# A small vision tower on eight cores: transposes of attention probabilities in 64-query pairs, a copy moved to VectorE, routing weights spread through DRAM, one block

## The chip, the cores and the metric

One Trainium2 chip, all 8 cores (two dies of four). The time is the device time of the slowest core in microseconds (us). Cores 0 to 3 work on the first batch item, 4 to 7 on the second. Every core computes the whole 1024-token tower for its item, apart from the last attention and the last expert layer, where it handles only its own quarter of the tokens. The cores exchange nothing.

## The reference

The input is (2, 64, 128, 64): batch, channels, time, series. Everything is float32. After a tokenizer (windowed DFT and a projection) there are 1024 tokens of width 64, and then

```python
h = tok(x)
h = h + softmax(ln(h) W ln(h)^T / 8) ln(h)                  # L0 attention, one head
h = h + sum over the top 2 of 16 experts of SwiGLU(ln(h))   # L0 experts, hidden width 128
h = h + ln2(scale * softmax(q k^T + bias[j - i]) v proj)    # L1 attention, relative bias
h = h + (t + sum over the top 2 of 8 experts), t = ln(h)    # L1 experts, GELU
h = h + encoder(ln(h))                                      # L2: 4 layers of linear attention and MLP
h = h + top 2 of 6 experts (ln(h))                          # L2 experts
h = h + 8-head attention (ln(h))                            # L3, own 256 queries
h = h + shared MLP + top 2 of 4 experts (ln(h))             # L3, own 256 tokens
```

Each `ln` is a layer norm without affine part. The routing weights of a token are two numbers, all others zero.

## The kernel before, in words

The program is a row of stages, each a function that opens its own block (`nc.Block()`). A block holds one instruction stream for each engine; inside it the engines meet only at semaphores, which the program counts by name (`tw.counter`). At a block's end all engines meet at a barrier. There are 17 blocks. Tokens lie as `h` [128 partitions, 8 tiles, 64].

**Norm stage** (`norm_stage`, L493; class `Norm`, L364). VectorE takes statistics of each half of the tokens (L416), adds epsilon (L425) and centres them (L439), GpSimd takes the power -1/2 (L432, about 1.05 us a half), VectorE scales (L470), TensorE transposes into PSUM banks (L569), and ScalarE (L551) and VectorE (L535) copy the two halves out as `xt`. The first half's statistics and root are often taken in the stage before (`begin`, L382; `begin_root`, L387). TensorE issues three times three products on idle data into bank 1 to keep its clock up (`keep_warm`, L473 and L236): three at once, three after the first half's statistics, three after the second's, before the transposes.

**Attention** (`attention_stage`, L590). A unit is 128 queries against 1024 keys: 8 units in the first and second attention, 16 in the last (4 pairs of heads, 2 query tiles, 2 heads). At step i TensorE makes the scores of unit i (two products of 64 rows, L649, each two passes in fp32), then transposes unit i-2 (L664, 8 instructions into banks 4 and 5), then a part of the value products of an earlier group of 4 units (L682). VectorE takes the maximum (L758 and L761) or, in the second attention, adds the bias strips and takes the maximum in one (L748, L752). ScalarE takes the exponential (L723). The transposed probabilities are copied out of bank 4 by VectorE (L771) and out of bank 5 by ScalarE (L712); in the second attention ScalarE makes both copies (L710, L712). TensorE waits for the copy of each bank before it writes that bank again.

**Router** (class `Router`, L1123). VectorE finds the top two experts and their weights in a chain of 11 steps (14 with a second softmax), each over two halves (`choose`, L1283). Its last two steps split the weights into a rounded part and the rest (L1384, L1389), since they are used by a product in a reduced format (float32r, one pass). TensorE turns the table (L1240), and VectorE (L1393) and ScalarE (L1269) copy it out as `ct`. In ScalarE's queue four activations of expert products stand ahead of that copy (`beside_turn`, L1431). GpSimd fills the selector matrix (L1277).

**L0 experts** (`swiglu_experts_stage`, L1632). Tokens are in pairs, 64 rows each. For each expert e: a product of selector and `ct` spreads its weights over all rows (L1672); VectorE multiplies the tokens by them (L1714); TensorE makes the weighted hidden product (`weighted_products`, L1442), VectorE multiplies it by the activated other one (L1724), TensorE adds the result into Y (L1688). TensorE's order in loop step e is:

```python
            for e in range(E0):
                if e + 2 < E0:
                    spread_over_rows(e + 2)
                if ups.ahead < e + ups.ahead < E0:
                    ups.products(pe, e + ups.ahead)
                if e + 1 < E0:
                    ups.weighted_products(pe, e + 1)
                pe.wait_ge(hid_ready.sem, hid_ready(e + 1))
```

SyncE's queue of this stage (L1652) loads the later weights and the bias strips of the second attention (4 MB). GpSimd waits for the weights before it takes the next norm's first root (L1662).

**Other expert stages** (`pair_experts_stage`, L1744, and `own_experts_stage`, L1882) spread with one-pass products and stay as they are inside. **Encoder** (`encoder_layers_stage`, L2014): its transposes of keys (L2384) and its query products (L2445) are the other places with 64-row operands; its last copies (L2299) leave `h`. **Store** (L2730) is a block of its own.

## Time and profile before

| | |
|---|---|
| median of 3 runs | 394.85 us (392.68 to 415.85) |
| the profiled execution | 394.68 us, span of its slowest core (6) 392.8 us |
| spans of the cores | 384.8 (core 4) to 392.8 us (core 6) |
| mean granted TensorE clock | 0.990 (core 4) to 0.965 (core 6) |
| bias strips, 4 MB | 20.6 us from issue to landing |

Stages of core 6, from the first instruction to the end of the last one that the next stage needs, in us from the span's start:

| stage | from | to |
|---|---|---|
| tokenizer | 0.7 | 20.63 |
| norm | 20.93 | 25.24 |
| L0 attention | 25.54 | 58.49 |
| norm and router | 58.81 | 68.58 |
| L0 experts | 68.83 | 122.61 (GpSimd to 123.17) |
| norm | 123.49 | 127.02 |
| L1 attention | 127.31 | 163.17 |
| norm and router (first normalised rows at 164.86, first transpose at 166.36) | 163.46 | 175.05 |
| L1 experts | 175.65 | 187.13 (GpSimd to 187.68) |
| encoder | 187.99 | 283.54 (GpSimd to 283.90) |
| norm and router (ScalarE's table load 1.28, with the activation behind it 1.5) | 284.21 | 297.42 |
| L2 experts | 297.68 | 312.84 (GpSimd to 313.38) |
| norm | 313.70 | 317.11 |
| L3 attention | 317.40 | 375.20 |
| norm and router | 375.52 | 383.59 |
| L3 experts | 383.86 | 390.59 |
| store | 390.87 | 392.8 |

A line of the timeline says when something starts, how long it is busy, on which engine, at which line, and how often it was merged; PEld is TensorE's weight load, which overlaps the products. In brackets stands the idle time of the engine ahead of it and what ended it. The end of a product is modelled, so products are best compared from start to start.

### The profile page before, as it was taken

The numbers are of one execution on the slowest core, as the hardware profiler recorded it, in microseconds if no ns is written. First come the engines' busy times: TensorE is split into PE (matmuls) and PEld (weight loads), VectorE is DVE, ScalarE is ACT, GpSimd is POOL, SyncE is SP. The second block draws the span as 40 slices with busy tenths as digits, with TensorE's granted clock in tenths as the row PEclk, the third lists the DMA queues.
The fourth block names the chain that finished last, engine by engine and source line by source line (L and its number), as shares of the span: only waits on it lengthen the run. The fifth ranks groups of instructions, "written<-read, shape, count | busy, mean of one in ns | idle before, by whom it ended". The sixth has DMA issues, their size and how long they took to land. (4 is left out here: it accounts for less than half of the span.)

```text
span 392.8 us, 5655 instructions; the slowest of 8 cores (384.8 to 392.8 us)
## 1 busy us (share of the span) xinstructions
PE 343.6 (87%) x2101; PEld 199.3 (51%) x2101; DVE 208.5 (53%) x602; ACT 165.1 (42%) x307; POOL 53.5 (14%) x77
## 2 busy tenths in 40 slices
PE   5878998999997999589788897998798889999985
PEld 4734554333324456444565665766554455555652
DVE  1056727655565852665654537447344368666242
ACT  1116716233311894150556554365553137555321
POOL 0020023000002020500522112222200110000120
PEclk9998999999999999899999688699999999999999
DMA  7992000891000000100000000000000000000000
GB/s 177 224 248 97 2 3 1 189 397 57 0 2 1 0 2 0 53 3 0 2 1 2 0 3 0 2 0 2 0 1 2 0 0 3 0 2 0 2 1 8
DMA packets 4391, 14.56 MB, mean 37 GB/s; under 512 B 910, under 2 KB 3342, under 8 KB 3852
## 3 DMA queue, kind: packets, MB, share of 16 engines
q1 hardware_dynamic: 4364, 14.20, 13.6%
q8 instruction: 17, 0.28, 0.3%
q14 instruction: 10, 0.08, 0.1%
HBM read 14.13 MB, written 0.07 MB: 36 GB/s over the span
## 5 line engine op out<-in xcount | busy, mean ns | idle before, releaser
L236 PE MATMUL ps<-idle 128*128 128x512 f32 x167 | 54.4, 454 | 12.0 <-PEq L616 5.3
L432 POOL TENSOR_TENSOR ln_rstd<-ln_widened,minus_half 128x4 f32<-128x4 f32 (+1 forms) x31 | 31.9, 1036 | 201.9 <-DVE ln_widened L425 201.9
L236 PEld LDWEIGHTS ps<-idle 128*128 128x128 f32 x167 | 32.4, 207 | 23.5 <-issue 13.8
L664 PEld LDWEIGHTS ps<-w_full,a_prob 128*128 128x128 f32 x256 | 28.2, 143 | 22.8 <-issue 11.9
L758 DVE TENSOR_REDUCE a_raw_max<-ps 128x1 f32<-128x1024 f32 x24 | 29.4, 1224 | 16.7 <-PE ps L649 16.3
L664 PE MATMUL ps<-w_full,a_prob 128*128 128x128 f32 x256 | 35.6, 283 | 1.0 <-ACT a_prob L723 0.3
L682 PE MATMUL ps<-a_prob_t,xn 128*64 128x256 f32 x256 | 32.9, 388 | 0.2 <-issue 0.2
L649 PE MATMUL ps<-xt,a_q 64*128 64x512 f32 x96 | 27.5, 654 | 3.1 <-ACT a_prob L723 3.0
L712 ACT COPY a_prob_t<-ps 128x512 f32<-128x512 f32 x32 | 18.9, 590 | 25.3 <-PE ps L664 25.3
L723 ACT ACTIVATE a_prob<-ps,a_nmax 128x1024 f32<-128x1024 f32 x24 | 26.9, 1120 | 4.7 <-DVE a_nmax L761 4.6
L1468 ACT ACTIVATE x_silus<-ps 128x1024 f32<-128x1024 f32 x16 | 16.1, 1022 | 30.0 <-PE ps L1442 30.0
L1724 DVE TENSOR_TENSOR x_hid<-x_silus,ps 128x1024 f32<-128x1024 f32 x16 | 19.5, 1221 | 16.4 <-PE ps L1442 15.1
L682 PEld LDWEIGHTS ps<-a_prob_t,xn 128*64 128x64 f32 x256 | 16.4, 136 | 9.9 <-issue 3.5
L771 DVE COPY a_prob_t<-ps 128x512 f32<-128x512 f32 x24 | 16.4, 683 | 4.3 <-PE ps L664 4.3
L1442 PE MATMUL ps<-xt,early 64*128 64x512 f32 x64 | 17.6, 636 | 0.5 <-ACT x_silus L1468 0.5
L1688 PE MATMUL ps<-x_hid,w_full 128*64 128x512 f32 x64 | 17.3, 618 | 0.4 <-DVE x_hid L1724 0.4
L1442 PE MATMUL ps<-x_xs,early 64*128 64x512 f32 x64 | 16.9, 605 | 0.0
L820 POOL TENSOR_TENSOR h<-h,a_y 128x128 f32<-128x128 f32 x12 | 5.5, 456 | 74.8 <-DVE a_y L801 74.3
L1856 DVE TENSOR_TENSOR xp_hid<-xp_a,ps 128x1024 f32<-128x1024 f32 x7 | 8.5, 1220 | 9.7 <-PE ps L1776 9.6
L1714 DVE TENSOR_TENSOR x_xs<-xt,ps 128x512 f32<-128x512 f32 x16 | 11.0, 687 | 4.0 <-PE ps L1672 3.7
L649 PEld LDWEIGHTS ps<-xt,a_q 64*128 64x128 f32 x96 | 7.6, 188 | 10.9 <-issue 5.4
L2243 ACT ACTIVATE xt<-ps,w_full 128x256 f32<-128x256 f32 x12 | 6.8, 564 | 14.2 <-PE ps L2338 13.8
(248 smaller groups left out, 553.1 us busy)
## 6 DMA issues: line engine op xcount, KB each, us to landing
bias_strips<-in_toeplitz SPq DMA_DIRECT2D x1, 4096.0 KB, 20.6
w_full<-in_full SPq DMA_DIRECT2D x1, 2109.0 KB, 23.0
early<-in_early SPq DMA_DIRECT2D x2, 1028.0 KB, 15.8
mid<-in_mid SPq DMA_DIRECT2D x2, 866.0 KB, 8.4
series<-in_x SPq DMA_DIRECT2D x4, 256.0 KB, 8.4
series<-in_x SPq DMA_DIRECT2D x2, 320.0 KB, 6.1
qk_rows<-in_qk SPq DMA_DIRECT2D x1, 512.0 KB, 4.6
series<-in_x SPq DMA_DIRECT2D x2, 192.0 KB, 8.5
```

The source lines that it names most:

```text
L236: self.nc.tensor.matmul(self.ps[:, bank, :], self.idle[:, 0:P], self.idle[:, :], start=True, stop=True)
L432: pool.tensor_tensor(self.rstd[:, t], self.widened[:, t], self.tw.minus_half[:, t], ALU.pow)\
L649: mm = nc.tensor.matmul(ps[:, S_BANK + 2 * (i % 2) + r, :], query(g, j, nt)[row], keys[row, :], start=True, stop=True)
L664: mm = nc.tensor.transpose(ps[:, T_BANK + half, k * P:(k + 1) * P], prob[:, u % 2, (4 * half + k) * P:(4 * half + k + 1) * P], tw.w("ident"))
L682: mm = nc.tensor.matmul(ps[64 * j:64 * j + 64, O_BANK + g % 2, 0:Q], value(members[j], 2 * (w % 4) + w // 4), prob_t[:, g % 2, j, w, :], s ...
L712: nc.scalar.copy(prob_t[:, g % 2, j, 4:8, nt * P:(nt + 1) * P], ps[:, T_BANK + 1, :].rearrange("p (a b) -> p a b", a=4)).then_inc(pt_secon ...
L723: nc.scalar.activation(prob[:, i % 2, :], source, ACT.Exp, bias=nmax[:, i:i + 1], scale=scale, accum_out=total[:, g, nt, j:j + 1]).then_in ...
L758: nc.vector.tensor_reduce(raw_max[:, i:i + 1], source, AX.X, ALU.max, negate=True)\
L771: nc.vector.tensor_copy(prob_t[:, g % 2, j, 0:4, nt * P:(nt + 1) * P], ps[:, T_BANK, :].rearrange("p (a b) -> p a b", a=4)).then_inc(pt_fi ...
L1442: mm = nc.tensor.matmul(tw.ps[:, bank + r, :], tw.early[row, first:first + H0], tokens[row, :], start=True, stop=True)
L1688: mm = nc.tensor.matmul(ps[D * r:D * r + D, Y, :], tw.w("l0_w3")[:, e * D:(e + 1) * D], hid[:, e % 2, r * BANK:(r + 1) * BANK], start=(e = ...
L1724: nc.vector.tensor_tensor(hid[:, e % 2, :], silus[:, e % ups.buffers, :], tw_banks(tw, ups.second_bank(e)), ALU.mult)\
```

## The change

1. **Transposes.** Each unit's probabilities are transposed in 16 instructions, 64 queries by 128 keys each, the lower and upper 64 queries in turn, the lower into bank 4 and the upper into bank 5. A bank then holds all 1024 keys of 64 queries. Both copies can be taken when all are done, and TensorE waits for both before the next unit's. In all three attentions VectorE copies bank 4 and ScalarE bank 5.
2. **Weights through DRAM.** In the L0 experts only the experts 0 to 2 are spread by a product, now in plain fp32 (two passes); the split of the weights into two parts and its two router steps are gone there. For the other 13, SyncE writes `ct` (256 KB) to DRAM, waits for it, and reads each expert's two rows back, each to 64 partitions (26 DMAs of 128 KB), ahead of the loads of later weights and strips.
3. **One block.** All stages add to one block. In place of the 16 barriers between them there are waits for what is needed: on each half of `h` ahead of its statistics, on `xt` ahead of an attention's products, on both copies of `ct` and on the selectors. The norm behind the encoder puts its idle products into bank 3 and waits for the encoder's copies before its transposes. Two tiles (`qk_rows`, `table`) are now kept for the whole program.

```diff
+    def wait_turned(self, pe):
+
+        first, last = self.counter("ln_xt_copied"), self.counter("ln_xt_last")
+        pe.wait_ge(first.sem, first(0))
+        pe.wait_ge(last.sem, last(0))
+
+    def wait_weights(self, engine):
+
+        first, second = self.counter("rt_first_kept"), self.counter("rt_second_kept")
+        engine.wait_ge(first.sem, first(0))
+        engine.wait_ge(second.sem, second(0))
...
-        block = ctx.enter_context(nc.Block())
+        block = tw.block
...
         for b in range(self.begun, self.halves):
+            wait_rows(dve, b)
             self.tile_moments(dve, x, b, b_first + b)
...
-            norm.keep_warm(pe, IDLE, 0, warm, True)
+            norm.keep_warm(pe, idle, 0, warm, True)
             for i in range(H):
+                if left:
+                    pe.wait_ge(left.sem, left(i - 1))
...
-                    for half in range(2):
-                        if u >= 1:
-                            copied = pt_second if half else pt_first
-                            pe.wait_ge(copied.sem, copied(u))
-                        for k in range(4):
-                            mm = nc.tensor.transpose(ps[:, T_BANK + half, k * P:(k + 1) * P],
-                                                     prob[:, u % 2, (4 * half + k) * P:(4 * half + k + 1) * P],
-                                                     tw.w("ident"))
-                        mm.then_inc(p_turned.sem, 1)
+                    if u >= 1:
+                        pe.wait_ge(pt_first.sem, pt_first(u))
+                        pe.wait_ge(pt_second.sem, pt_second(u))
+                    for k in range(NT):
+                        for half in range(2):
+                            mm = nc.tensor.transpose(ps[:, T_BANK + half, k * D:(k + 1) * D],
+                                                     prob[rows_of(half), u % 2, k * P:(k + 1) * P], tw.w("ident")[rows_of(half), rows_of(half)])
+                            if k == NT - 1:
+                                mm.then_inc(p_turned.sem, 1)
...
-                    if bias_strips is not None:
-
-                        nc.scalar.copy(prob_t[:, g % 2, j, 0:4, nt * P:(nt + 1) * P],
-                                       ps[:, T_BANK, :].rearrange("p (a b) -> p a b", a=4)).then_inc(pt_first.sem, 1)
-                    nc.scalar.copy(prob_t[:, g % 2, j, 4:8, nt * P:(nt + 1) * P],
-                                   ps[:, T_BANK + 1, :].rearrange("p (a b) -> p a b", a=4)).then_inc(pt_second.sem, 1)
+                    nc.scalar.copy(prob_t[:, g % 2, j, :, nt * P + D:(nt + 1) * P],
+                                   ps[:, T_BANK + 1, :].rearrange("p (a b) -> p a b", a=NT)).then_inc(pt_second.sem, 1)
...
-                if bias_strips is None and 2 <= i < U + 2:
+                if 2 <= i < U + 2:
...
-        self.LAST = 14 if second_softmax else 11
+        self.LAST = 14 if second_softmax else 9 if paired else 11
...
+            tw.wait_weights(sp)
+            sp.dma_start(tw.spread_rows, tw.ct[:, :]).then_inc(weights_out, 16)
+            sp.wait_ge(weights_out, 16)
+            for e in range(BY_PRODUCT, E0):
+                for r in range(2):
+                    sp.dma_start(rows[D * r:D * r + D, e - BY_PRODUCT, :],
+                                 tw.spread_rows[D * r + e:D * r + e + 1, :].to_broadcast([D, BANK]))\
+                        .then_inc(spread_landed[e], 16)
...
-                if e + 2 < E0:
+                if e + 2 < BY_PRODUCT:
                     spread_over_rows(e + 2)
...
-                dve.wait_ge(spread.sem, spread(e + 1))
                 if e >= 2:
                     dve.wait_ge(up2.sem, up2(e - 1))
-                nc.vector.tensor_tensor(xs[:, e % 2, :], tw.xt[:, :], ps[:, SPREAD, :], ALU.mult).then_inc(scaled.sem, 1)
+                if e < BY_PRODUCT:
+                    dve.wait_ge(spread.sem, spread(e + 1))
+                    weights = ps[:, SPREAD, :]
+                else:
+
+                    dve.wait_ge(spread_landed[e], 32)
+                    weights = rows[:, e - BY_PRODUCT, :]
+                nc.vector.tensor_tensor(xs[:, e % 2, :], tw.xt[:, :], weights, ALU.mult).then_inc(scaled.sem, 1)
...
-            tw.ct = tw.sb("ct0", [P, BANK], F32R, ctx=l0)
-            tw.sel128 = tw.sb("sel128", [P, E0 * 2, D], F32R, ctx=l0)
+            tw.ct = tw.sb("ct0", [P, BANK], ctx=l0)
+            tw.sel128 = tw.sb("sel128", [P, BY_PRODUCT * 2, D], ctx=l0)
```

## Rows read from the trace of the kernel before

**Rows 1.** Timeline of the L3 attention, one unit, TensorE
```profile
345.44 1.09 PE L664 MATMUL ps<-w_full,a_prob 128*128 128x128 f32 x8
...
346.47 1.08 PE L682 MATMUL ps<-a_prob_t,xn 128*64 128x256 f32 x8
...
347.48 1.13 PE L649 MATMUL ps<-xt,a_q 64*128 64x512 f32 x4
...
348.54 1.09 PE L664 MATMUL ps<-w_full,a_prob 128*128 128x128 f32 x8
```
**Rows 2.** Timeline of the L0 experts, one expert
```profile
97.83 0.50 PE L1672 MATMUL ps<-ct,sel 128*128 128x512 f32 x1
98.26 0.30 PEld L1442 LDWEIGHTS ps<-xt,early 64*128 64x128 f32 x4 [0.25 <-issue]
...
100.36 1.22 DVE L1724 TENSOR_TENSOR x_hid<-x_silus,ps 128x1024 f32<-128x1024 f32 x1 [1.30 <-PE ps L1442]
101.19 0.19 PEld L1672 LDWEIGHTS ps<-ct,sel 128*128 128x128 f32 x1 [0.81 <-issue]
```
**Rows 3.** Timeline of the first encoder layer, TensorE
```profile
199.40 1.12 PE L2445 MATMUL ps<-en_cw,en_qt 64*128 64x64 f32 x16
200.35 1.11 PE L2569 MATMUL ps<-qk_rows 64*128 64x128 f32 x16
...
194.96 0.46 PE L2384 MATMUL ps<-w_full,en_ek 64*128 64x64 f32 x4
195.35 0.71 PE L2356 MATMUL ps<-x,w_full 128*128 128x128 f32 x4
```
**Rows 4.** Timeline of the L0 attention, VectorE
```profile
35.59 1.22 DVE L758 TENSOR_REDUCE a_raw_max<-ps 128x1 f32<-128x1024 f32 x1 [1.10 <-PE ps L649]
...
37.67 1.23 DVE L758 TENSOR_REDUCE a_raw_max<-ps 128x1 f32<-128x1024 f32 x1
...
39.00 0.68 DVE L771 COPY a_prob_t<-ps 128x512 f32<-128x512 f32 x1
...
39.92 1.23 DVE L758 TENSOR_REDUCE a_raw_max<-ps 128x1 f32<-128x1024 f32 x1 [0.24 <-PE ps L649]
```
**Rows 5.** Timeline of the L1 attention, TensorE's transposes of two units
```profile
138.07 1.09 PE L664 MATMUL ps<-w_full,a_prob 128*128 128x128 f32 x8
...
140.15 1.09 PE L664 MATMUL ps<-w_full,a_prob 128*128 128x128 f32 x8
```
**Rows 6.** Timeline, end of the first router and expert 1's value-out product
```profile
68.21 0.37 ACT L1269 CAST ct<-ps 128x256 fp32r<-128x256 f32 x1
...
76.67 1.08 PE L1688 MATMUL ps<-x_hid,w_full 128*64 128x512 f32 x4
```
**Rows 7.** DMAs: one issue from the timeline, then sizes and us to landing
```profile
68.83 1.11 SPq L1656 DMA_DIRECT2D mid<-in_mid  x2
...
qk_rows<-in_qk SPq DMA_DIRECT2D x1, 512.0 KB, 4.6
...
out_h<-h SPq DMA_DIRECT2D x1, 64.0 KB, 1.6
```
**Rows 8.** Timeline at the boundaries behind the L0 attention and the L0 experts
```profile
57.50 0.99 POOL L820 TENSOR_TENSOR h<-h,a_y 128x128 f32<-128x128 f32 x2
...
58.84 0.50 DVE L416 BATCH_NORM_STATS2 ln_moments<-h 128x6 f32<-128x128 f32 x2 [1.42 <-PEq L616]
...
122.11 1.06 POOL L432 TENSOR_TENSOR ln_rstd<-ln_widened,minus_half 128x4 f32<-128x4 f32 x1 [58.79 <-DVE ln_widened L425]
122.20 0.41 DVE L1736 TENSOR_TENSOR h<-h,ps 128x256 f32<-128x256 f32 x1
...
123.52 0.50 DVE L416 BATCH_NORM_STATS2 ln_moments<-h 128x6 f32<-128x128 f32 x2 [0.91 <-PEq L1646]
```
**Rows 9.** Timeline behind the L1 attention and behind the encoder
```profile
163.50 3.49 PE L236 MATMUL ps<-idle 128*128 128x512 f32 x9 [4.30 <-PEq L616]
...
284.25 2.31 PE L236 MATMUL ps<-idle 128*128 128x512 f32 x9 [2.17 <-PEq L2098]
284.31 0.76 DVE L470 TENSOR_TENSOR xn<-ln_xc,ln_rstd 128x256 f32<-128x256 f32 x2 [1.18 <-PEq L2098]
```

More of the change, by code:

```diff
@@ L490, in passed, with norm_stage @@
             s.passed(halves)
-def norm_stage(tw, src, affine=None, keep=None, router=None, load=None, norm=None, warm=3, own=False):
+def norm_stage(tw, src, wait_rows, affine=None, keep=None, router=None, load=None, norm=None, warm=3, own=False, idle=1, left=None):
     nc = tw.nc
     turned, xt_copied, xt_last = tw.counter("ln_turned"), tw.counter("ln_xt_copied"), tw.counter("ln_xt_last")
-    IDLE = 1
     with ExitStack() as ctx:
@@ L525, in _ @@
         def _(dve):
-            norm.rows(dve, src, 0)
+            norm.rows(dve, src, 0, wait_rows)
             for g in range(H):
@@ L1378, in choose @@
             wait_step(b, hits + 2)
-            done(b, nc.vector.tensor_tensor(both[:, half(b)], c2[:, half(b), 0], c2[:, half(b), 1], ALU.add))
-        for b in range(self.halves):
+            if self.paired:
+                done(b, nc.vector.tensor_tensor(self.parts(b, 0)[0], self.by_pair(c2[:, half(b), 0]),
+                                                self.by_pair(c2[:, half(b), 1]), ALU.add))
+            else:
+                done(b, nc.vector.tensor_tensor(both[:, half(b)], c2[:, half(b), 0], c2[:, half(b), 1], ALU.add))
+        for b in range(0 if self.paired else self.halves):
             wait_step(b, hits + 3)
@@ L1384, in choose @@
             done(b, nc.vector.tensor_copy(high.bitcast(F32R), whole))
-        for b in range(self.halves):
+        for b in range(0 if self.paired else self.halves):
             wait_step(b, hits + 4)
@@ L1645, in swiglu_experts_stage @@
     IDLE = 2
+    weights_out = nc.alloc_semaphore("x0_weights_out")
+    spread_landed = {e: nc.alloc_semaphore(f"x0_landed{e}") for e in range(BY_PRODUCT, E0)}
     with ExitStack() as ctx:
+        rows = tw.sb("x0_rows", [P, E0 - BY_PRODUCT, BANK], ctx=ctx)
         hid = tw.sb("x0_hid", [P, 2, 2 * BANK], ctx=ctx)
         yt = tw.sb("x0_yt", [P, BANK], ctx=ctx)
-        block = ctx.enter_context(nc.Block())
+        block = tw.block
         @block.sync
         def _(sp):
+            tw.wait_weights(sp)
[6 more added lines that the diff above has]
+                        .then_inc(spread_landed[e], 16)
             for raw, src in later:
@@ L1734, in _ @@
                 dve.wait_ge(y_ready.sem, y_ready(b + 1))
-                rows = h[:, TPG * b:TPG * b + TPG, :]
-                nc.vector.tensor_tensor(rows, rows, ps[:, FINAL[b], 0:TPG * D].rearrange("p (k d) -> p k d", d=D),
+                tokens = h[:, TPG * b:TPG * b + TPG, :]
+                nc.vector.tensor_tensor(tokens, tokens, ps[:, FINAL[b], 0:TPG * D].rearrange("p (k d) -> p k d", d=D),
                                         ALU.add).then_inc(y_added.sem, 1)
-    for s in (up, up2, spread, silu, scaled, hid_ready, down):
+    for s in (up, up2, silu, scaled, hid_ready, down):
         s.passed(E0)
+    spread.passed(BY_PRODUCT)
     for s in (y_copied, y_ready, y_added):
@@ L2110, in encoder_layers_stage @@
         yt = sb("yt", [P, G, HALF])
-        table = sb("table", [P, 1])
+        table = tw.table
         once, once_rstd = sb("once", [P, NT]), sb("once_rstd", [P, NT])
-        block = ctx.enter_context(nc.Block())
+        block = tw.block
         def normed_queries(engine, b):
@@ L2148, in _ @@
                 else:
-                    norm.rows(dve, h, 0)
+                    norm.rows(dve, h, 0, wait_added)
                     for b in range(G):
@@ L2602, in vit_tower_kernel @@
         tw.bias_added = nc.alloc_semaphore("bias_added")
+        tw.tokens_made = [nc.alloc_semaphore(f"tokens_made{b}") for b in range(G)]
         tw.qk_landed = nc.alloc_semaphore("qk_landed")
         a3 = tw.sb("a3", [P, HEADS, P])
+        qk_rows = tw.sb("qk_rows", [P, 2, HEADS // 2, P])
+        tw.table = tw.sb("table", [P, 1])
         tw.xn = tw.sb("xn", [P, NT, D])
```

99 lines of the change are left out of this document (65 added, 34 removed).

## Prediction

> **What bounds the kernel now.** I read the chain that ended last first, and it is of little use here: it reaches back only to the start of the last compute stage, since it is cut at the barrier between two blocks. What follows is therefore read stage by stage from the timeline, by the stage table above. In the attention stages TensorE is the end of things: one unit (1024 keys of 128 queries) of the last attention starts its transposes at 345.44, the value products 1.03 us later, the scores 1.01 after that and the next transposes 1.06 after that, 3.10 us in all, with the three parts back to back [rows 1]. In the expert stage with 16 experts it is the same: 3.36 us from one weight-spreading product to the next, and inside it the spread takes 0.43 [rows 2]. Between stages there is a chain through VectorE (statistics), GpSimd (root) and TensorE (transposes), and in it stand the barriers. So the three places to look at are the 32 units, the 16 experts and the 16 boundaries.
>
> **Transposes in pairs.** Eight instructions of 128 rows by 128 columns a unit become sixteen of 64 rows, moving 64 columns each, the two row halves in turn and into two banks. Now eight take 1.03 us [rows 1]. The nearest row has the very shape, 64\*128 weights and 64x64 moving, with row halves alternating into two banks: sixteen in 0.95 us, 59 ns each (the first two of [rows 3]). The other row of that shape has all of them in one row half: four in 0.39 us, 98 ns each (the last two of [rows 3]). The change alternates the halves, so I take 59 ns: 16 x 59 = 0.95 us. The bounds are 0.9 and 16 x 98 = 1.57 us. Beyond that the scores too are 64-row products, so one switch between 128-row and 64-row use of the array goes (each of the three parts of a unit is now over 1.0 us for some 0.86 us of streaming: 4 passes of 512 columns, two at a time, at the 0.43 of a spread pass [rows 1, 2]). Together I take 0.1 us off a unit in which all three parts run, with 0 and 0.25 as ends. There are 14 of those (2, 2 and 10 in the three attentions): -1.4 us.
>
> In the other units, before the value products begin, VectorE is as busy as TensorE. In the first attention two periods take 39.92 - 35.59 = 4.33 us, 2.17 each; from the start of a reduction (1.23, with a small scaled maximum behind it) to the end of VectorE's copy (0.68) it is 37.67 to 39.68, so VectorE can't go below some 2.05 [rows 4]. Both copies can now start only when all sixteen are done, half a microsecond later for the first half. In rows 4 this costs nothing, since VectorE is still in its reduction until then; and the next transposes wait for VectorE's copy in either form. With a shorter TensorE part the period falls to 2.08, close to VectorE's own: five periods in each of two attentions by 0.09, -0.9 us. In the second attention the first copy moves from ScalarE to VectorE. Its period is 2.08 now, with TensorE filling it with 1.02 and 1.06 [rows 5]; VectorE, whose add-and-maximum takes the place of the reduction, would need its 2.05 and an extra read of an accumulator: 2.15 as an estimate. That is +0.07 in five periods, +0.3 us; in the two units with value products (3.10 us) it hides. ScalarE's relief buys nothing, as TensorE fills the period too. Attention in sum: -2.0 us. If TensorE's cover were gone, the moved copy would cost at most 0.68 x 8 = 5.4 us.
>
> The Trainium skill speaks against this part: the page "TensorE: Matmul & The Clock Gate", section "LDWEIGHTS (loading the stationary operand)", says that a weight load costs by its columns alone, a load of few rows as much as one of 128, some 107 ns. By that alone sixteen loads would take 1.7 us and a unit would grow by 0.7. The first two of rows 3 have such loads at 59 ns each; the page's section "Part 3: Packing small matmuls — row/col tiling" lets loads for another row group overlap, and with it the trace agrees.
>
> **Weights through DRAM.** Of 16 spreads 13 go. But the three that stay become fp32, two passes of 0.43 instead of one. Count from the end of ScalarE's copy of the routing weights, 68.58. Now the second value-out product (expert 1) ends at 77.7, 9.1 us after it [rows 6]. In the new order, with 0.97 for each pair of hidden products and 1.0 for a value-out product: spread 0.9, products to 1.9, spread to 2.8, weighted to 3.8, spread to 4.6, weighted to 5.6, out to 6.6, products and weighted to 8.5, out to 9.5. So +0.4 there, where one saved spread is already in. Then twelve periods lose 0.43 each, 3.36 to 2.93, as VectorE has only 1.22 [rows 2] and, for the half as wide product with the tokens, about the 0.68 of a copy of that width [rows 4]: 1.9 us of work in one, and ScalarE less: -5.2. Sum -4.8 us. Four VectorE steps of the router (cast and rest, both halves) go too, some 0.5 us; I count nothing, because the routing copy of the second half stands on ScalarE behind four activations that end just when it begins, 68.2 [rows 6].
>
> The rows of expert 3 are wanted by VectorE between its product for expert 1 and that for expert 2, at the latest some 9.5 us after 68.58, or TensorE stands. SyncE issues one write of 256 KB, waits for it, and issues two reads a expert of 128 KB, 0.55 us each to issue [rows 7]. A DMA that has the queue for itself lands in 1.6 us (64 KB) to 4.6 us (512 KB) [rows 7]. I take 3.0 for the write and 3.0 for the reads: 0.1 + 0.5 + 3.0 + 1.2 + 3.0 = 7.8 us, in time. With 4.6 twice it is 11.0, 1.5 us late, once. After that 1.2 us a expert of issuing feeds a need of 2.93. The loads of later weights and of the 4 MB bias strips queue behind these 26 on SyncE, some 18 us later than now; the strips took 20.6 us to land (table above) and are needed in the second attention, whose first scores come some 12 us after even that. Hidden; bounds 0 and +2 us.
>
> **One block.** Sixteen barriers between stages go, each replaced by waits for the one thing needed. After the first attention GpSimd's sum ends at 58.49 and VectorE's statistics start at 58.84 [rows 8], 0.35 later, of which I leave 0.1 for the hand-over itself. By the stage table eight others are of this size: 9 x 0.25 = 2.2; the first (embedding), where the statistics of the first half needn't wait for ScalarE's copy, 0.4; the one behind the second router, 0.6 wide now, 0.4. Sum 3.0. Behind each of the three expert stages that hand on to a norm, the barrier also waits for GpSimd's root of the first half: it ends at 123.17, VectorE's sum ended at 122.61 (0.91 of idle time before the statistics), and the statistics come at 123.52 [rows 8]. Here 0.9 goes, and GpSimd is free when the second root is asked for: 3 x 0.9 = 2.7. At two boundaries TensorE itself is late, because nine idle products that keep its clock up are issued behind the barrier: at 163.50 they take 3.49 us, at half clock, and the transposes follow at 166.36, 1.5 after their input at 164.86 (table above); at 284.25 they take until some 286.4, while the normalised rows are there at 285.07 [rows 9]. Without the barrier six of the nine (all nine at the encoder's end) run while TensorE would stand: 1.3 us at the first (three still wait, and the clock may still be low there), and 1.8 at the second, 0.7 of barrier and 1.1 of idle products, until ScalarE's table load (1.5 us by the table above, and then right behind ScalarE's last copy, to 285.0) becomes the last. Sum 3.1. All boundaries: -8.8 us, from -4 (if most of the 0.3 us is fetching of instructions, that stays) to -11.
>
> **Sum.** -2.0 - 4.8 - 8.8 = -15.6 us. The profiled execution took 394.68 us with a span of 392.8; it becomes 377.2 and, with the same 1.9 us around it, 379.1. The median before, 394.85, is 0.2 above that execution, so the forecast is **379 us**, -4%. About 2% is what a measurement of this kernel can tell from no change.
>
> **Rivals.**
> (a) The barriers are not what costs: the time at a boundary is instruction fetch, which stays in one long block. For it: the 0.6 behind the second router has no engine that is late. Against it: the 0.9 ones all wait for a root that ends just before. Then 4 us instead of 8.8: 384 us. Chance 0.13.
> (b) The weight rows land late, each time: reads of one row by 64 partitions on eight cores, 2 us late at first and somewhat behind for some experts, +4: 383 us. For it: nothing in the trace reads one DRAM row so often. Against: 2.93 us a expert for 256 KB. Chance 0.07.
> (c) The other side: the two row halves don't overlap in transposes. Place: TensorE, all 32 units. With the 98 ns of the one-sided row [rows 3] a unit grows by 16 x 0.098 - 0.95 = 0.6 us, 19 in all, and the time is 398 us, slower than before. If a 64-row transpose costs what a 128-row one does now, 1.03 / 8 = 129 ns, it is 1.1 a unit, 35 in all, 414. It decides from 0.95 + 15.6 / 32 = 1.44 us a unit, 90 ns each. For it: rows of one-sided transposes are the only 64-row transposes. Against: the alternating row of the same shape. Chance 0.04 for each of the two sizes.
> (d) TensorE's clock. Core 6, the slowest, has a mean granted clock of 0.965 and a span of 392.8, core 4 has 0.990 and 384.8 (table above), the difference lying in the encoder layers, which the change doesn't touch inside. Shifted in time, the low stretches can come or go: 373 or 385 us. Chance 0.07, half each.
>
> **From these the numbers.** Forecast 0.65, its own range 375 to 383. The range of 8 in 10 takes in (a), (b) and (d): 372 to 387. Faster by over 2% (below 386.9): 0.86; within 2%: 0.10 (the lesser (c), and (a) with (b) or (d) together); slower: 0.04.
>
> **What would show it.** In the changed profile: the transposes' group with 512 instructions, a unit near 0.95 us from first transpose to value products; a unit of the last attention near 3.0; expert period 2.93, without a wait of VectorE for the rows; the norm statistics at most 0.1 behind the sums before them; no long idle of TensorE behind 160 and at the encoder's end; the chain reaching back over more than the last stage. Wrong would make it: transposes above 1.4 us a unit; an expert period still above 3.2; boundaries still 0.3 wide; or a clock below 0.96 on the slowest core.

## The result, and the profile after

The changed kernel takes 373.66 us (median of 4 executions, 370.87 to 374.23) against 393.76 us for the kernel before in the same comparison; the ratio is 0.949, 95% interval 0.939 to 0.958. The forecast was 379 us, the range 372 to 387. The direction and the range hold, but the time lies below the 375 to 383 that the forecast gave to its own terms; the lower end of the wide range, 372, was there for a shift of the clock's low stretches (rival (d)). The gain in the profiled execution is 21.4 us of span (392.8 to 371.4, core 6 before, core 1 after), where 15.6 were forecast. So 5.8 us are to be explained, and, as it turns out, more than that, since two terms were too large and one far too small.

In some executions the cores of a die run 15 us or more longer, at a granted clock of 0.92 or less (in every execution of E7, E8, E9 and E11, which are therefore read only from the traces of their other cores); where runs are compared below by a "median core span", it is the median over all executions of the spans of the cores with a mean granted clock of 0.955 or more. It is 388.6 us before (140 spans) and 366.6 us for the changed kernel (74 spans). All line numbers are those of each kernel's own file.

The chain that ended last now reaches over the whole program, from the page of the changed kernel:

```profile
PE 62%; DVE 19%; ACT 5%; POOL 5%; issue 3%; DMA 2%; SPq 2%; DVEq 0%; POOLq 0%
```

TensorE is most of it, with VectorE in the norms and in the units without value products. Each stage, counted from the end of the one before it, so that a boundary belongs to the stage behind it (read from the timelines as in the table ahead of the prediction):

| stage | before | after | difference |
|---|---|---|---|
| tokenizer | 20.63 | 20.09 | -0.5 |
| norm | 4.61 | 4.18 | -0.4 |
| L0 attention | 33.25 | 30.28 | -3.0 |
| norm and router | 10.09 | 9.78 | -0.3 |
| L0 experts | 54.03 | 50.15 | -3.9 |
| norm | 4.41 | 3.54 | -0.9 |
| L1 attention | 36.15 | 34.99 | -1.2 |
| norm and router | 11.88 | 12.20 | +0.3 |
| L1 experts | 12.08 | 11.61 | -0.5 |
| encoder | 96.41 | 95.87 | -0.5 |
| norm and router | 13.88 | 12.02 | -1.9 |
| L2 experts and norm | 19.69 | 18.68 | -1.0 |
| L3 attention | 58.09 | 51.59 | -6.5 |
| norm, router, L3 experts, store | 17.60 | 16.42 | -1.2 |

The three attentions give 10.7 us (some 10 without their boundaries), where 2.0 were forecast. A unit of the last attention, TensorE's timeline after, the answer to [rows 1]:

```profile
321.15 0.66 PE L684 MATMUL ps<-w_full,a_prob 64*128 64x64 f32 x16
321.73 1.08 PE L702 MATMUL ps<-a_prob_t,xn 128*64 128x256 f32 x8
322.75 1.13 PE L669 MATMUL ps<-xt,a_q 64*128 64x512 f32 x4
323.71 0.66 PE L684 MATMUL ps<-w_full,a_prob 64*128 64x64 f32 x16
```

From start to start the sixteen transposes take 321.73 - 321.15 = 0.58 us, 36 ns each, where eight took 1.03 before and 0.95 was forecast. From the scores to the transposes it is 0.96 instead of 1.06; it is 0.96 and 0.97 also in E2 and E3, which keep 64 rows, and 1.06 in E1 with 128, so this is the saved switch between 128-row and 64-row use. The unit is 2.56 instead of 3.10 us. In a unit of the second attention without value products the distance is 1.93 (before 2.08, [rows 5]):

```profile
127.34 0.71 PE L684 MATMUL ps<-w_full,a_prob 64*128 64x64 f32 x16 [0.99 <-DVE a_prob_t L787]
129.27 0.71 PE L684 MATMUL ps<-w_full,a_prob 64*128 64x64 f32 x16 [0.30 <-DVE a_prob_t L787]
```

Now TensorE waits for VectorE's copy (0.30), so these units have changed their bound.

The L0 experts, start and steady part, core 1; the routing copy ends at 64.33:

```profile
64.42 0.33 SPq L1689 DMA_DIRECT2D spread_rows<-ct  x1
68.36 6.70 SPq L1693 DMA_DIRECT2D x_rows<-spread_rows  x11
72.98 0.69 DVE L1763 TENSOR_TENSOR x_xs<-xt,x_rows 128x512 f32<-128x512 f32 x1 [0.78 <-DMA x_rows<-spread_rows]
73.72 1.08 PE L1731 MATMUL ps<-x_hid,w_full 128*64 128x512 f32 x4
...
79.57 1.08 PE L1731 MATMUL ps<-x_hid,w_full 128*64 128x512 f32 x4
...
82.50 1.08 PE L1731 MATMUL ps<-x_hid,w_full 128*64 128x512 f32 x4
```

The period is 2.93 us, as forecast. The second value-out product starts at 73.72 and the next product 1.0 later, 10.4 after the routing copy, where 9.5 was forecast: the three fp32 spreads take 1.03 to 1.06 each with their switch, not 0.9. The boundary behind these experts, the answer to [rows 8]:

```profile
113.97 1.06 POOL L446 TENSOR_TENSOR ln_rstd<-ln_widened,minus_half 128x4 f32<-128x4 f32 x1 [56.29 <-DVE ln_widened L439]
114.06 0.42 DVE L1785 TENSOR_TENSOR h<-h,ps 128x256 f32<-128x256 f32 x1
114.51 0.50 DVE L430 BATCH_NORM_STATS2 ln_moments<-h 128x6 f32<-128x128 f32 x2
```

VectorE's statistics start 0.03 us after its sum, while GpSimd is still at its root; before, 0.91 lay between. One boundary lost what it had won. Windows behind the L1 attention on core 0 (us; busy time and count of each engine; PEclk; DMA share; GB/s):

```profile
150.00:153.00 3.00, 0.18 (x1) 0.18 (x2) 2.35 (x9) 0.00 (x0) 2.09 (x2) 0.99 0.00 0
153.00:156.00 3.00, 3.00 (x13) 1.95 (x15) 1.48 (x4) 0.37 (x1) 2.69 (x4) 0.50 0.00 0
156.00:159.00 3.00, 3.00 (x18) 1.97 (x20) 1.90 (x25) 0.34 (x2) 0.00 (x0) 0.50 0.00 0
```

The idle products no longer stand behind a barrier, so six of nine run at once. Then TensorE does nothing for 3 us, the granted clock falls from 0.99 to 0.50, its lower level of 1.2 GHz, and the router runs its products there. The kernel before has such a pause at this place as well, and a fall of the clock behind it; its core 0:

```profile
158.00:161.00 3.00, 0.00 (x0) 0.00 (x0) 2.35 (x8) 0.00 (x0) 1.75 (x2) 1.00 0.00 0
161.00:164.00 3.00, 2.31 (x6) 1.86 (x7) 1.99 (x7) 1.49 (x2) 1.87 (x4) 0.51 0.40 106
164.00:167.00 3.00, 2.76 (x27) 2.23 (x27) 0.72 (x3) 0.37 (x1) 1.16 (x2) 0.92 0.19 74
```

What differs is how long the clock stays low, and what runs meanwhile. In the kernel before it is low for 3.4 us on six cores and for 6.8 on two, and mostly the nine idle products fall into it; in the changed kernel it is 6.8 us on three cores and 10.2 on five. The first transpose starts 1.84 us after the last sum on core 1, where it was 3.62 on core 6 before (its product is at 166.79; the 166.36 of the stage table is its weight load), but by the routing copy these 1.78 us are lost again, and 0.3 more.

### The profile page after: what moved, and what is told of

Same layout as the page of the kernel before. It is cut to its first block, busy times and chain, and to the rows that moved or that the text cites. A ratio compares the mean times of both kernels' runs of the same rounds, so it can differ in the third digit from the quotient of the medians.

```text
span 371.4 us, 6009 instructions; the slowest of 8 cores (365.4 to 371.4 us)
## 1 busy us (share of the span) xinstructions
PE 325.4 (88%) x2347; PEld 189.1 (51%) x2347; DVE 211.0 (57%) x606; ACT 163.7 (44%) x299; POOL 52.0 (14%) x77
## 4 chain that ended last, share of the span: by engine, by line
PE 62%; DVE 19%; ACT 5%; POOL 5%; issue 3%; DMA 2%; SPq 2%; DVEq 0%; POOLq 0%
PE ps L1472 8%; PE ps L702 7%; PE ps L669 5%; POOL ln_rstd L446 5%; PE ps L1731 4%; PE ps L248 3%; DVE a_raw_max L774 3%; PE ps L684 3%; DMA series<-in_x 2%; PE ps L2513 2%; DVE ln_moments L430 2%; DVE a_logits L764 2%; DVE a_prob_t L787 2%; PE ps L2521 2%; PE ps L1841 2%
## 5 line engine op out<-in xcount | busy, mean ns | idle before, releaser
L248 PE MATMUL ps<-idle 128*128 128x512 f32 x167 | 51.2, 436 | 4.3 <-DVE ln_moments L430 3.2
L248 PEld LDWEIGHTS ps<-idle 128*128 128x128 f32 x167 | 31.1, 198 | 14.2 <-DVE ln_moments L430 5.9
L684 PEld LDWEIGHTS ps<-w_full,a_prob 64*128 64x128 f32 x512 | 20.5, 141 | 24.7 <-issue 22.8
L684 PE MATMUL ps<-w_full,a_prob 64*128 64x64 f32 x512 | 22.6, 228 | 5.6 <-DVE a_prob_t L787 5.3
L787 DVE COPY a_prob_t<-ps 128x512 f32<-128x512 f32 x32 | 21.9, 684 | 5.1 <-PE ps L684 5.1
L1907 DVE TENSOR_TENSOR xp_hid<-xp_a,ps 128x1024 f32<-128x1024 f32 x7 | 8.5, 1221 | 10.1 <-PE ps L1826 10.1
L430 DVE BATCH_NORM_STATS2 ln_moments<-ps 128x6 f32<-128x128 f32 x32 | 7.9, 288 | 8.6 <-PE ps L2531 4.3
```

The source lines that it names most:

```text
L248: self.nc.tensor.matmul(self.ps[:, bank, :], self.idle[:, 0:P], self.idle[:, :], start=True, stop=True)
L684: mm = nc.tensor.transpose(ps[:, T_BANK + half, k * D:(k + 1) * D], prob[rows_of(half), u % 2, k * P:(k + 1) * P], tw.w("ident")[rows_of(h ...
L787: nc.vector.tensor_copy(prob_t[:, g % 2, j, :, nt * P:nt * P + D], ps[:, T_BANK, :].rearrange("p (a b) -> p a b", a=NT)).then_inc(pt_first ...
```

## The experiments

My theory after these readings: the transposes are worth some 9 us and not 2, the barriers some 8, DRAM some 4; the low clock behind the second attention takes one and a half back. Each is undone alone, in the changed kernel.

**E1: wide transposes back.**

```diff
-  for k in range(NT):
-      for half in range(2):                      # 64 queries x 128 keys
+  for half in range(2):
+      for k in range(4):                         # 128 queries x 128 keys, banks split by keys
```

> The changed kernel with the eight 128-row transposes a unit put back, the two banks split by keys again, VectorE and ScalarE copying one bank each in all three attentions. Theory: the transposes are the missing part of the gain, 0.63 us a unit in pairs against 1.03: a unit with three parts goes from 2.56 back to 3.08 us (14 units, +7.3), a unit with two parts from 1.93 back to 2.08 (+1.5 in all), so some 382.5 us. Rival, the forecast's own term: transposes and their switches are worth 2 us, the rest of the surplus is at the boundaries: 375.7 us and units of 2.7.

Measured: median core span 376.0 us (31 spans), +9.4; the best execution 381.08. The unit, core 1, third attention:

```profile
328.10 1.09 PE L684 MATMUL ps<-w_full,a_prob 128*128 128x128 f32 x8
329.12 1.08 PE L702 MATMUL ps<-a_prob_t,xn 128*64 128x256 f32 x8
330.14 1.13 PE L669 MATMUL ps<-xt,a_q 64*128 64x512 f32 x4
331.20 0.98 PE L684 MATMUL ps<-w_full,a_prob 128*128 128x128 f32 x7
```

It is 3.10 again, with 1.02 of transposes and 1.06 from scores to transposes. On core 1 the first attention grows by 2.7 us (33.01 against 30.28), the second by 1.7, the last by 6.2 (57.84 against 51.59). The rival (+2) falls. Since the copies stayed as they were, all of this is TensorE's.

**E2: one row half first.** The same sixteen instructions, with `for half` outside of `for k`.

> The changed kernel with the same sixteen transposes a unit, but all eight of the lower queries first and then all eight of the upper ones. Theory: neighbouring transposes overlap only if they are in different row halves; then each costs the 98 ns of the one-sided row before, 1.57 us a unit instead of 0.63, +0.94 in 14 units with three parts and +0.6 in 18 with two: some 397 us, as slow as the kernel before or slower. Rival: a 64-row transpose is cheap in any order, because it moves only 64 columns: no change, 373.7 us, still 0.63 us a unit.

Measured: median core span 375.0 us (23 spans), +8.4, which contains clock as well: in the stages, the second attention grows by 1.1 and the last by 3.8 us. Core 4:

```profile
324.22 1.08 PE L702 MATMUL ps<-a_prob_t,xn 128*64 128x256 f32 x8
325.24 1.13 PE L669 MATMUL ps<-xt,a_q 64*128 64x512 f32 x4
326.20 0.96 PE L684 MATMUL ps<-w_full,a_prob 64*128 64x64 f32 x16
327.08 1.08 PE L702 MATMUL ps<-a_prob_t,xn 128*64 128x256 f32 x8
```

Sixteen take 327.08 - 326.20 = 0.88 us, 55 ns each, not 98. So both are half right: the order does matter (36 against 55 ns, 0.3 us a unit), but even with one half first the change would have gained. This order also fills one PSUM bank and then the other, where the changed kernel alternates between them, so row halves in turn and banks in turn were not separated. My 98 ns was a start-to-start of only four instructions, with the changeover to 128-row work behind them [rows 3]; that this is why it came out so high is likely, but no run shows it.

**E3: products instead of transposes.** `nc.tensor.transpose(out, prob, ident)` becomes `nc.tensor.matmul(out, prob, ident, start=True, stop=True)` at the same place.

> The changed kernel with the sixteen transposes written as plain fp32 products with the identity, same operands, same order. The forecast took its 59 ns from sixteen alternating fp32 products of this shape in the encoder. Theory: that row was the wrong one, because products cost more than transposes: 0.95 us a unit instead of 0.63, hidden in units with two parts (VectorE's 1.93 covers it) and +0.32 in 14 units: 378 us. Rival: product and transpose cost the same and the encoder's 59 ns have another cause: no change, 373.7 us.

Measured: median core span 402.4 us (28 spans), +36, far outside both. Core 0:

```profile
345.65 1.90 PE L684 MATMUL ps<-w_full,a_prob 64*128 64x64 f32 x32
347.48 1.08 PE L703 MATMUL ps<-a_prob_t,xn 128*64 128x256 f32 x8
348.49 1.13 PE L669 MATMUL ps<-xt,a_q 64*128 64x512 f32 x4
349.46 1.90 PE L684 MATMUL ps<-w_full,a_prob 64*128 64x64 f32 x32
```

The count is x32: each fp32 product stands in the trace as two matmuls, a transpose as one. Sixteen products take 1.83 us, 57 ns for each of the 32, and a unit 3.81. This names the error of the forecast's 59 ns: the "x16" of the encoder's row [rows 3] are eight products in two passes each (two halves of tokens, two pairs, two rows), and a pass of a product was taken for a transpose. Two neighbouring passes of one product are in the same row half, too; whether the pass itself or this order makes 57 of 36 ns wasn't separated.

**E4: barriers back.** `block = tw.block` becomes `block = ctx.enter_context(nc.Block())` in each stage; the finer waits stay.

> The changed kernel with a block and a barrier for each of the 17 stages again, all of its finer waits left in. Theory: the boundaries are worth what the stage table shows without the attentions and the experts, some 7.5 to 8.8 us: 381 to 382.5 us, 0.9 behind each of three expert stages, 0.25 at the ordinary ones, 1.8 behind the encoder. Rival (a) of the forecast: most of it is not the barrier: under 4 us, 377 or less. The boundary behind the second attention should cost 0 to 1.3, since in the changed kernel the clock falls there for longer.

Measured: median core span 376.3 us (30 spans), +9.7; best execution 380.79; against the kernel before 0.964 (0.958 to 0.970). Core 5:

```profile
114.97 1.05 POOL L446 TENSOR_TENSOR ln_rstd<-ln_widened,minus_half 128x4 f32<-128x4 f32 x1 [56.60 <-DVE ln_widened L439]
115.06 0.41 DVE L1785 TENSOR_TENSOR h<-h,ps 128x256 f32<-128x256 f32 x1
116.38 0.69 DVE L430 BATCH_NORM_STATS2 ln_moments<-h 128x6 f32<-128x128 f32 x2 [0.90 <-PEq L1678]
```

0.91 between sum and statistics, as in the kernel before. The encoder's end to the second routing copy is 13.90 us instead of 12.02, 1.9 as in the stage table; behind the second attention, from its last sum to the routing copy, it is 12.55 against 12.2 to 13.2 on the changed kernel's cores, so there the barrier cost nothing, or a little less. Over the six cores with a clock of 0.97 or more in that profile it is 11.98 to 12.68 us, and the clock is low for 3.4 us on two of them and for 6.8 on four: the barrier, with the nine idle products behind it, makes the low stretch shorter again. Rival (a) falls.

**E5: all experts spread by a product**, in the reduced format, with the router's two steps and without DRAM (`BY_PRODUCT = 16`, `F32R` tiles, the writes and reads removed).

> The changed kernel with all 16 experts spread by one-pass products again, weights split in two by the router's two last steps, nothing written to DRAM. Theory: 3.36 instead of 2.93 us for each of 13 experts, less the 0.9 to 1.3 us that the changed start costs more: the stage from the routing copy to the last sum goes from 50.2 back to 54.0 us, the whole to some 377.5. Rival: without a barrier and with faster attentions something else has moved too, and DRAM was worth 2 or less: 375.5 us.

Measured: median core span 371.9 us (28 spans), +5.3; the best execution, 380.87, had two cores at 378 and 379 with a clock of 0.959 while the other six stood at 368 to 374. The stage itself says more: from routing copy to last sum 53.88 us against 50.15, +3.7, with the spreads 3.36 apart, core 5:

```profile
83.68 0.50 PE L1701 MATMUL ps<-ct,sel 128*128 128x512 f32 x1
86.03 1.08 PE L1718 MATMUL ps<-x_hid,w_full 128*64 128x512 f32 x4
87.04 0.50 PE L1701 MATMUL ps<-ct,sel 128*128 128x512 f32 x1
```

The norm and router ahead of it takes 9.76 us, with the two steps, and 9.77 without: they were worth nothing, as forecast. The norm behind the experts takes 3.90 us instead of 3.54 on all eight cores, for a reason that wasn't followed up, so in the stages this edit costs 4.1 us.

**E6: TensorE kept busy behind the second attention.**

```diff
-  norm_stage(..., norm=norm_r1)
+  norm_stage(..., norm=norm_r1, warm=(3, 17, 3))   # idle products: at once, behind the first, the second statistics
```

> The changed kernel with 17 instead of 3 idle products behind the first half's statistics of the norm after the second attention. In the changed kernel TensorE stands for 3.2 us there (150.4 to 153.6), the granted clock is 0.50 from about 153 to 160, and the router behind it takes 10.4 us from the first transpose to the second routing copy's end, 8.7 in the kernel before. Theory: that idle time is why the barrier's end gave nothing there; filled, the clock stays at 1.00, and the stretch falls to some 8.2 us: 2 us less in all. Rival: the low clock comes at that place whatever TensorE does, or the idle products hold up the transposes: no change or +1 us.

Measured, core 0:

```profile
150.00:153.00 3.00, 2.99 (x14) 1.92 (x12) 2.31 (x8) 0.00 (x0) 2.17 (x3) 1.00 0.00 0
153.00:156.00 3.00, 2.38 (x25) 1.68 (x26) 1.39 (x8) 0.37 (x1) 2.04 (x4) 1.00 0.00 0
156.00:159.00 3.00, 2.54 (x14) 0.77 (x10) 3.00 (x38) 2.35 (x4) 0.00 (x0) 1.00 0.01 3
```

The clock stays at 1.00, and the stretch from last sum to routing copy is 10.1 us on the six cores that keep it, against 12.2 to 13.2: 2 to 3 us won there, more than expected. On the other two it is 11.4 and 11.6, with a low stretch of 3.4 us. But the median core span is 366.1 us (43 spans) against 366.6. The shortest execution, 367.37 us, is below every one of the changed kernel's (from 370.87), the next two, 372.37 and 372.75, are not: no gain in all is shown. In this profile the granted clock falls at 180 to 184 on all eight cores, inside the encoder, where it fell on three in the profile of the changed kernel. What the idle time costs at this place is shown; that the kernel is faster without it isn't.

**E7: only the wait for GpSimd's root put back**, in front of a begun norm's second statistics: `dve.wait_ge(self.rooted.sem, self.rooted(1))`.

> The changed kernel with one part of the barriers put back: a begun norm's second statistics wait for GpSimd's root of the first half. Theory: that root is what made the three boundaries behind expert stages 0.9 us wide: they are 0.85 to 0.9 wide again with no barrier at all, and the second root starts 0.9 later, 2.7 us in all. Rival: the width was the barrier itself: at most 0.6 us each, since the root ends 0.56 us after the sum (123.17 against 122.61 in the kernel before).

Measured, core 4:

```profile
113.36 1.06 POOL L446 TENSOR_TENSOR ln_rstd<-ln_widened,minus_half 128x4 f32<-128x4 f32 x1 [56.28 <-DVE ln_widened L439]
113.46 0.41 DVE L1787 TENSOR_TENSOR h<-h,ps 128x256 f32<-128x256 f32 x1
114.46 0.50 DVE L430 BATCH_NORM_STATS2 ln_moments<-h 128x6 f32<-128x128 f32 x2 [0.59 <-POOL ln_rstd L446]
```

0.59 us between sum and statistics, and the norm behind it is 4.09 instead of 3.54. Theory missed, rival right: of the 0.9 us 0.55 is the root and 0.35 the barrier.

**E8: only the rows that are read are written**, two writes of 26 KB in place of one of 256 KB.

> The changed kernel, writing to DRAM only the 26 rows of 2 KB that are read back (two writes of 26 KB) in place of all 128 (256 KB). Theory: the write's 3.9 us are mostly its size, and VectorE's wait of 0.78 us for the first rows is the write's: first read issued 2 us after the write instead of 3.9, no wait, 0.8 us less in the stage. Rival: the write's time is fixed cost of a DMA and its completion: the second issue adds 0.6, and the wait stays at 0.8 or grows to 1.4.

Measured, core 4, the changed kernel's core 4 first:

```profile
62.92 0.33 SPq L1689 DMA_DIRECT2D spread_rows<-ct  x1
66.35 6.85 SPq L1693 DMA_DIRECT2D x_rows<-spread_rows  x11
71.82 0.69 DVE L1763 TENSOR_TENSOR x_xs<-xt,x_rows 128x512 f32<-128x512 f32 x1 [1.13 <-DMA x_rows<-spread_rows]
72.21 1.08 PE L1731 MATMUL ps<-x_hid,w_full 128*64 128x512 f32 x4
```

```profile
62.71 0.74 SPq L1691 DMA_DIRECT2D spread_rows<-ct  x2
66.23 6.85 SPq L1695 DMA_DIRECT2D x_rows<-spread_rows  x11
70.41 0.68 DVE L1765 TENSOR_TENSOR x_xs<-xt,x_rows 128x512 f32<-128x512 f32 x1
72.01 1.08 PE L1733 MATMUL ps<-x_hid,w_full 128*64 128x512 f32 x4
```

From write to first read it is 3.52 us with two small writes and 3.43 with the large one, so the rival is right about the write. Yet VectorE's wait is gone on this core, and still the product comes 9.30 instead of 9.29 us after the write's issue and the stage is 50.15 us in both. The wait of 1.13 us was beside TensorE's work and cost nothing; neither theory had both halves. Core 2 of E8 says it more strongly: there VectorE waits 2.44 us and takes the first rows 10.31 us after the routing copy, and the stage is still 50.15 us. So even that isn't too late with three experts by a product. And the wait that is gone on core 4 isn't the small write's doing. From write to first read it is 2.02 us on core 6 of the changed kernel and 3.36 to 3.94 on the seven others; with two small writes it is 1.94 and 2.00 on two cores and 3.38 to 3.93 on six. Which cores get the short time changes from run to run, and why it is one or the other wasn't found. The Trainium skill ("DMA: Bandwidth & Descriptors", section "Anatomy of one DMA — SWDGE (gpsimd) path") gives a DMA a fixed part of about 2.0 us, mostly for the confirmation that the last byte has landed, and little for the bytes; that the time hardly depends on the size agrees with these rows, though this is SyncE's queue, and only the cores at 1.94 to 2.02 us come out at that figure.

**E9: two experts by a product**, with the small write.

> The changed kernel with the small write and only two experts spread by a product. Theory: one fp32 spread of 1.05 us goes, and the rows of expert 2, on hand some 7.5 us after the routing copy, are now wanted 2 us earlier than expert 3's were, about 6 us after it: TensorE waits about 1.5, so the stage (50.15 us from routing copy to last sum) stays or grows by up to 0.5. Rival: the rows come early enough and the stage shrinks by 1.0, to 49.1.

Measured, core 0:

```profile
70.88 0.69 DVE L1766 TENSOR_TENSOR x_xs<-xt,x_rows 128x512 f32<-128x512 f32 x1 [2.44 <-DMA x_rows<-spread_rows]
71.63 1.13 PE L1472 MATMUL ps<-x_xs,early 64*128 64x512 f32 x4 [0.99 <-DVE x_xs L1766]
```

Here the rows are late on the path, TensorE stands, and the stage takes 50.83 us, +0.7. On this core the first read was issued 3.65 us after the write. On core 1 it was 1.98, and the rows are taken 7.14 us after the routing copy instead of 8.19:

```profile
71.31 0.69 DVE L1766 TENSOR_TENSOR x_xs<-xt,x_rows 128x512 f32<-128x512 f32 x1 [1.39 <-DMA x_rows<-spread_rows]
```

There the stage takes 49.78 us, -0.4, on the rival's side. These are the only two cores at full clock in this stage, so two by a product is a gain or a loss by how fast the write comes back on that core; three isn't sensitive to it (E8), and four wasn't run. The kernel of this run has the last two experts share one semaphore; that concerns only the end of the stage.

**E11: both copies of the second attention on ScalarE.** The `nc.scalar.copy` of bank 4 comes back there, VectorE's goes.

> The changed kernel with both copies of the second attention on ScalarE again. With transposes of 0.63 us TensorE needs only 1.6 us of a unit with two parts, so it no longer covers a slow engine. Theory: VectorE's 1.92 us a unit is better than ScalarE's: exponential and two copies are 1.15 + 0.1 + 2 x 0.59 less overlaps, some 2.15 to 2.3: +0.25 to +0.4 in five units, 1 to 2 us in that stage. Rival, the forecast: the moved copy costs 0.07 a unit, so undoing it gives 0.3 us back.

Measured, core 1: transposes at 125.75, 127.85, 129.96 and 132.06, 2.10 us apart instead of 1.93, ScalarE without idle time among them; the stage takes 35.34 us against 34.99. So +0.35, smaller than the theory's 1 to 2 and of the other sign than the forecast's -0.3: the moved copy is a small gain.

**E13 and E14: the changed kernel again, and E6 with E8 together.**

> The changed kernel itself once more, on the chip of the next runs, to have more executions of it. Theory: 371 to 375 us in undisturbed executions, with a stretch of TensorE at half clock on every core behind the second attention, 12 to 13 us from its last sum to the second routing copy's end.

> The changed kernel with both the 17 idle products behind the second attention and the small write to DRAM. Theory: the low clock behind the second attention is gone on most cores and 2.8 us with it there (10.1 instead of 12.2 to 13.2 from the last sum to the routing copy); the small write gives nothing, as it only removes a wait of VectorE beside TensorE's work; 371 us against 373.5 in all. Rival: the low stretch only moves on into the encoder, where it costs as much: no difference to the changed kernel.

Measured: the changed kernel's three shortest executions of seven are 370.91, 370.98 and 371.12 us, with 12.6 to 13.1 us from last sum to routing copy. E14's shortest of eight is 372.88, its median core span 367.2 (48 spans) against 366.6; the stretch behind the second attention is 10.15 us on four cores, 11.0 to 11.6 on the others, where the clock still fell. No difference in all, the rival's outcome.

What a fall of the clock costs can be read from the encoder, which is the same in all these kernels (end of its first norm's copies to its last copy, per core, with the stretches of clock 0.5 beside it):

| | no stretch | one | two |
|---|---|---|---|
| before | 85.28 (cores 0, 4) | 88.64 to 88.70 (1, 3, 5, 7) | 91.97 (6) |
| changed | 85.26 to 85.28 (3, 6, 7) | 88.66, 88.68 (0, 2) | 92.22 to 92.30 (1, 4, 5) |

(Core 2 before had a shorter one, and 86.23.) Each stretch of 10 to 11 us costs 3.4. The slowest core has two of them in either kernel, so the comparison of the stage table is a fair one; and the changed kernel's best spans, 364 us, are what it takes with none in the encoder (core 3 of E13's profile, at 364.3 us, still has the one behind the second attention).

## Why the prediction came out as it did

**Transposes: the step that failed.** "Eight instructions become sixteen, 16 x 59 = 0.95 us" and the 0.1 us off a unit. Measured are 0.58 us and 0.54 off a unit with three parts (0.44 of transposes, 0.10 of the switch), beyond the bounds of 0 and 0.25, and 0.15 off a two-part unit of the second attention, where a loss of 0.07 was forecast. The attention term is -10 us instead of -2.0; E1 gives +9.4 when it is undone. The shape of the nearest row was right, but its operation wasn't a transpose and its count not of products (E3). So this is the term of the sum that was mis-sized, 59 ns where 36 was measured, and with it a mechanism was left out: a product takes two passes, a transpose one. Rival (c) fell twice over: taken in turn the transposes do go faster than one-sided ones (36 against 55 ns, E2), and one-sided ones at 55 ns are still far from the 90 from which it decides.

**The rule weighed against it.** A load of 107 ns whatever its rows, from the Trainium skill ("TensorE: Matmul & The Clock Gate", section "LDWEIGHTS (loading the stationary operand)"), would have made sixteen 1.7 us. The prediction kept it off with the overlap of row groups alone. E2 shows that this wasn't the whole reason: with no other row half beside them for eight instructions, loads and transposes together still start 55 ns apart, about half the page's figure. Taking the halves (and with them the banks) in turn is worth the step from 55 to 36.

**The moved copy.** "0.07 us a unit, +0.3": E11 shows -0.35 instead. VectorE's period is 1.93 us, not 2.15, since its read of the accumulator and the start of a copy overlap with their neighbours; and with short transposes TensorE was no longer the cover that made the choice indifferent.

**DRAM.** The period of 2.93 is exact, the two router steps are worth nothing as said (E5), and VectorE takes the first rows 7.8 to 9.05 us after the routing copy (8.65 on core 1), where 7.8 was worked out. The deadline of 9.5 was too early, as 10.31 still cost nothing (E8). That they come at 7.8 on some cores and 9.05 on others, as the write takes 2 us or more than 3.3, was not foreseen. The start was mis-sized: 10.4 us instead of 9.5, as an fp32 spread takes 1.05 with its switch. The stage gives 3.9 where 4.8 plus a boundary of 0.25 was forecast, and 3.7 in E5, or 4.1 with the norm behind it.

**One block.** 8.8 us forecast; the stages without attentions and L0 experts show some 7, E4 gives 9.7 in medians of spans that the clock moves by 3.4 at a time. The boundaries behind expert stages give 0.9 each as said, of which the root is 0.55 (E7), not nearly all. The encoder's end gives 1.9 (1.8 and 0.4 for the boundary behind the router forecast). The second attention's boundary gives nothing instead of 1.3: "the clock may still be low there" was seen, but not that with the idle products run early the low stretch gets longer and falls on the router's own products (3.4 us on most cores before, 6.8 and 10.2 after; with the barriers back, E4, 3.4 and 6.8; with more idle products, E6, none on six cores).

**Rival (b)** fell: the rows come after 7.8 to 9.05 us, and 10.31 would still have been in time. **Rival (d)** did not decide the difference: two stretches in the encoder before and after.

**In sum** the terms were -2.0, -4.8 and -8.8, and measured are -10, -3.6 and some -8: two errors of about one microsecond each hide beside one of eight. The time fell into the wide range by luck: its lower end stood for rival (d), whose cause was not the one at work, and what brought the time down to it was a term that was five times too small.

## What to carry to other kernels

Before a row lends its price to a new instruction, compare the operation as well as the shape, and divide by passes: an fp32 product stands in the trace twice, a transpose once. A wait of an engine beside the bound costs nothing until what it feeds is late (2.44 us of VectorE's on core 2 of E8, which TensorE didn't feel, against 2.44 on core 0 of E9, which it did). Read such a landing on several cores before you set a size by it, since the same write came back in 2 us on some and in more than 3.3 on others. Taking a barrier away also moves the idle work that kept the clock up, so look at what TensorE does in the stretch behind it, and measure such a fix on the whole kernel, as the fall may only move on.

## What the runs showed of the hardware

- Fp32 transposes of 64 rows by 128 columns, 64 columns moving: 36 ns from start to start with row halves and banks in turn, 55 ns with one row half and bank after the other, 57 ns for each pass of an fp32 product of that shape; 128-row transposes 128 ns.
- A write of 256 KB to DRAM and its completion held SyncE's next issue back by 2.02 us on one core and 3.36 to 3.94 on the others, two writes of 26 KB by 1.94 and 2.00 on two cores and 3.38 to 3.93 on the others.
- After 3 to 4 us without work of TensorE behind the second attention the granted clock was 0.50 for 3.4 or 6.8 us before the change and for 6.8 or 10.2 us after it. A stretch of 10 to 11 us in the encoder cost 3.4 us, and in E6 all eight cores had one beginning within 3 us of each other.
